# A linear-attention stage with both halves of the tokens interleaved, 32x32 tiles on TensorE, and the mean of the values folded into their weight

## The diff under test

Both halves are written out one beside the other, each with four PSUM banks and tiles of its own, and every engine has one fixed order over both halves. The scores are made by 32x32 tiles: for each sequence of 32 tokens and each pair of heads, 32 rows of keys and 64 columns of queries, where two masked copies of the queries (`qm`) stand in place of `qblk`. The outputs are products of 32x32 against 16 columns, one for each sequence and head. The mask is one of 32 columns (`cm`), and the masked scores of a half are 2048 values in a row instead of 8192. The mean over each head's values is taken out of Wv ahead (`Wvc`), so the steps of `centre` go. The power -0.5 of the variance is taken on GpSimd for 64 values in a row instead of Sqrt on ScalarE and a reciprocal on VectorE. Tanh stands in place of Exp for the routing score. ScalarE copies keys, values and outputs out of PSUM, and the MLP has two pairs of banks for a half instead of four.

```diff
+        xn = [c.xn_late, sb("la_xn1", [P, HT, D])]
...
+        qe = [early[h][:, 0:4 * D].rearrange("p (t h x) -> p t h x", t=HT, h=LH) for h in H]
+        ke = [early[h][:, 4 * D:8 * D].rearrange("p (t h x) -> p t h x", t=HT, h=LH) for h in H]
+        AT = [early[h][:, :].rearrange("p (m r x q) -> p m r x q", m=2, r=4, q=S) for h in H]
+        wide = both("wide", [P, FC * HN])
+        qm = [wide[h][:, 0:4 * HN].rearrange("p (u g n) -> p u g n", u=2, g=CH) for h in H]
+        keT = [wide[h][:, 4 * HN:6 * HN].rearrange("p (g n) -> p g n", g=CH) for h in H]
...
+        B = [[c.bank[4 * h + n] for n in range(4)] for h in H]
+        PS = [c.PS[:, 4 * h:4 * h + 4, :] for h in H]
...
+                def deviation(h):
+                    gp.wait_ge(dve.sem, dve.at[f"mse{h}"])
+                    nc.gpsimd.tensor_tensor(dev[h][:, :], ms[h][:, :], c.mhalf[:, 0:1].to_broadcast([P, HT * LH]), ALU.pow).then_inc(pool.sem, 1)
...
-                with te.Fori(0, 2) as i:
-                    te.wait_ge(dve.sem, dve.after("res1", i - 1))
...
+                def keys_by_features(h):
+                    te.wait_ge(dve.sem, dve.at[f"ke{h}"])
+                    for n, src in ((2, qe), (0, ke)):
+                        if n == 0:
+                            te.wait_ge(act.sem, act.at[f"gate{h}"])
+                        for g in range(CH):
+                            for t in T:
+                                mm = nc.tensor.transpose(B[h][n + g][:, t * P:(t + 1) * P],
+                                                         src[h][:, t, GRP * g:GRP * (g + 1), :].rearrange("p h x -> p (h x)"), ident)
+                        mm.then_inc(pe.sem, 1)
...
+                def scores(h):
+                    te.wait_ge(dve.sem, dve.at[f"keT{h}"])
+                    te.wait_ge(act.sem, act.at[f"keT{h}"])
                     for t in T:
...
-                            for n in range(2):
-                                mm = nc.tensor.matmul(B[2 * g + n][:, :], keT[:, g, t * P:(t + 1) * P],
-                                                      qblk[t % 2][:, g, 4 * n:4 * n + 4, :].rearrange("p h q -> p (h q)"), start=True, stop=True)
...
-                        for h in range(LH):
-                            mm = nc.tensor.matmul(B[4 + t // 2][:, (t % 2) * D + h * LVD:(t % 2) * D + (h + 1) * LVD],
-                                                  AT[t % 2][:, h * P:(h + 1) * P], v[:, t, h * LVD:(h + 1) * LVD], start=True, stop=True)
...
+                            for s in range(TB):
+                                at = t * P + s * S
+                                for r in R:
+                                    rows = slice(r * S, (r + 1) * S)
+                                    mm = nc.tensor.matmul(B[h][r][s * S:(s + 1) * S, t * P + g * 2 * S:t * P + (g + 1) * 2 * S],
+                                                          keT[h][rows, g, at:at + S], qm[h][rows, :, g, at:at + S], start=True, stop=True)
...
+                    for m in range(2):
+                        if m:
+                            te.wait_ge(act.sem, act.at[f"oa{h}"])
+                        for x in range(8):
+                            t, g, n = 2 * m + x // 4, x // 2 % 2, x % 2
+                            for r in R:
+                                head = GRP * g + 2 * r + n
+                                for s in range(TB):
+                                    rows = slice(s * S, (s + 1) * S)
+                                    at = (t % 2) * D + head * LVD
+                                    mm = nc.tensor.matmul(B[h][s][rows, at:at + LVD], AT[h][rows, m, r, x, :],
+                                                          v[h][rows, t, head * LVD:(head + 1) * LVD], start=True, stop=True)
...
+                def hidden(h, f):
+                    if f == 0:
+                        te.wait_ge(dve.sem, dve.at[f"z{h}"])
+                        te.wait_ge(act.sem, act.at[f"z{h}"])
+                    if f >= 2:
+                        te.wait_ge(dve.sem, dve.at[f"p{f-2}_{h}"])
+                    for n, name in enumerate(("L1_attn_w1", "L1_attn_w3")):
...
+                te.wait_ge(folded, 9)
+                te.wait_ge(dve.sem, dve.at["2norm0"])
+                turn(0, 0, xn2[0])
+                values(0)
+                te.wait_ge(dve.sem, dve.at["2norm1"])
+                turn(1, 0, xn2[1])
+                gates(0)
+                values(1)
+                keys_by_features(0)
+                gates(1)
+                scores(0)
+                outputs(0)
+                keys_by_features(1)
+                te.wait_ge(dve.sem, dve.at["yg0"])
+                turn(0, 0, y[0])
+                scores(1)
+                projected(0)
+                outputs(1)
+                te.wait_ge(dve.sem, dve.at["3norm0"])
+                turn(0, 0, xn2[0])
+                hidden(0, 0)
+                te.wait_ge(dve.sem, dve.at["yg1"])
+                turn(1, 0, y[1])
+                hidden(0, 1)
+                projected(1)
+                hidden(0, 2)
+                hidden(0, 3)
+                te.wait_ge(dve.sem, dve.at["3norm1"])
+                turn(1, 0, xn2[1])
+                hidden(0, 4)
+                hidden(0, 5)
+                closing(0)
+                for f in range(FC):
+                    hidden(1, f)
+                closing(1)
...
-                        for r in range(GRP):
-                            op = nc.scalar.mul(qblk[t % 2][:, :, r, :], qeT[:, :, t * P:(t + 1) * P], c.qmask[:, r:r + 1])
...
+                    nc.scalar.activation(qk[h][:, :, 0:P], PS[h][:, :, 0:P], ACT.Silu).then_inc(act.sem, 1)
+                    nc.scalar.copy(qk[h][:, :, P:D], PS[h][:, :, P:D]).then_inc(act.sem, 1)
+                    nc.scalar.copy(v[h][:, :, :], PS[h][:, :, D:2 * D]).then_inc(act.sem, 1)
...
+                    nc.scalar.activation(nabs[h][:, :], nabs[h][:, :], ACT.Tanh, scale=0.5).then_inc(act.sem, 1)
...
+                        op = nc.scalar.mul(qm[h][:, n, 1, :], B[h][3][:, :], pm[:, n:n + 1])
...
+                def outputs(h):
+                    for m, name in enumerate("ab"):
+                        sc.wait_ge(pe.sem, pe.at[f"o{name}{h}"])
+                        for s in range(TB):
+                            rows = slice(s * S, (s + 1) * S)
+                            op = nc.scalar.copy(flat(ao[h][rows, 2 * m:2 * m + 2, :]), B[h][s][rows, :])
                         op.then_inc(act.sem, 1)
...
-                    sc.wait_ge(dve.sem, dve.after("mse", i))
-                    nc.scalar.activation(dev[:, :], ms[:, :], ACT.Sqrt).then_inc(act.sem, 1)
...
+                        sc.wait_ge(act.sem, act.at[f"o{name}{h}"])
+                        nc.scalar.activation(sq[h][:, 2 * m:2 * m + 2, :], ao[h][:, 2 * m:2 * m + 2, :], ACT.Square).then_inc(act.sem, 1)
...
+                    nc.vector.scalar_tensor_tensor(out=by_head(Wvc[:, k, :]), in0=bc(Wvm[:, k, :], 2, LVD), scalar=-1.0 / LVD,
+                                                   in1=by_head(c.w["L1_attn_Wv"][:, k, :]), op0=ALU.mult, op1=ALU.add).then_inc(folded, 1)
...
-                    def centre(n):
-
-                        ve.wait_ge(pe.sem, pe.after("oB" if n else "oA", i))
-                        step(nc.vector.tensor_reduce(mu[:, of(n)], heads(B[4 + n][:, :]), AX_X, ALU.add), f"mu{n}", i)
-                        step(nc.vector.tensor_scalar(mu[:, of(n)], mu[:, of(n)], 1.0 / LVD, None, ALU.mult), f"mus{n}", i)
-                        step(nc.vector.tensor_tensor(heads(two(ao, n)), heads(B[4 + n][:, :]), bc(mu[:, of(n)], 2, LVD), ALU.subtract), f"d{n}", i, False)
...
+                def masked(h):
+                    ve.wait_ge(pe.sem, pe.at[f"A{h}"])
+                    for m, name in enumerate("ab"):
+                        step(nc.vector.tensor_tensor(AT[h][:, m, :, :, :],
+                                                     PS[h][:, :, m * 2 * P:(m + 1) * 2 * P].rearrange("p r (x q) -> p r x q", q=S),
+                                                     cm[:, :].unsqueeze(1).unsqueeze(1).to_broadcast([P, 4, 8, S]), ALU.mult), f"AT{name}{h}", False)
...
+                def scaled(h):
+                    ve.wait_ge(act.sem, act.at[f"sqb{h}"])
+                    step(nc.vector.tensor_reduce(ms[h][:, :], heads(flat(sq[h][:, :, :])), AX_X, ALU.add), f"ms{h}")
+                    step(nc.vector.tensor_scalar(ms[h][:, :], ms[h][:, :], 1.0 / LVD, EPS, ALU.mult, ALU.add), f"mse{h}", False)
+                    ve.wait_ge(pool.sem, pool.at[f"dev{h}"])
+                    step(nc.vector.tensor_tensor(heads(flat(y[h][:, :, :])), heads(flat(ao[h][:, :, :])), bc(dev[h][:, :], 2, LVD), ALU.mult), f"yd{h}")
+                    step(nc.vector.tensor_tensor(y[h][:, :, :], y[h][:, :, :], gate[h][:, :, :], ALU.mult), f"yg{h}", False)
...
+                norms(0)
+                conv(0)
+                norms(1)
+                route(0)
+                conv(1)
+                rope(0)
```

(203 more changed lines are left out.)

336 lines of the change are left out of this document (128 added, 208 removed).

## The computation

```python
def layernorm(x, w, b):
    mu = jnp.mean(x, axis=-1, keepdims=True)
    var = jnp.var(x, axis=-1, keepdims=True)
    return (x - mu) * jax.lax.rsqrt(var + EPS) * w + b
...
residual = x
h = layernorm(x, ln1_w, ln1_b)
h = jnp.transpose(h, (1, 0, 2))
...
h = jax.nn.silu(h_prev * conv_w[:, 0] + h * conv_w[:, 1])
q = jax.nn.silu(h @ Wq)
k = h @ Wk
v = h @ Wv
g = h @ Wg
...
q = rope(q, cos, sin)
k = rope(k, cos, sin)
logits = jnp.einsum('bhld,hdr->bhlr', v, router_w)
scores = jax.nn.softmax(logits, axis=-1)
idx = jnp.argmax(scores, axis=-1)
onehot = jnp.arange(RATIO) == idx[..., None]
masked_scores = jnp.where(onehot, scores, 0.0)
masked_indices = onehot.astype(q.dtype)
sum_indices = jnp.cumsum(masked_indices, axis=2)
norm_score = jnp.where(sum_indices == 0, 0.0, 1.0 / sum_indices)[..., None]
q_exp = q[:, :, :, None, :] * masked_scores[..., None] * norm_score
k_exp = k[:, :, :, None, :] * masked_indices[..., None]
...
qk = jnp.einsum('bhld,bhmd->bhlm', q_exp, k_exp) * HDK ** (-0.5)
causal = jnp.tril(jnp.ones((l, l), qk.dtype))
qk = qk * causal
o = jnp.einsum('bhlm,bhmd->bhld', qk, v)
o = o.transpose(0, 2, 1, 3)
mu = jnp.mean(o, axis=-1, keepdims=True)
var = jnp.var(o, axis=-1, keepdims=True)
o = (o - mu) * jax.lax.rsqrt(var + EPS)
o = jax.nn.silu(g) * o.reshape(b, l, d)
o = o @ Wout
attn_out = jnp.transpose(o, (1, 0, 2)) + residual
h2 = layernorm(attn_out, ln2_w, ln2_b)
mlp_out = jax.nn.silu(h2 @ w1) * (h2 @ w3) @ w2
return mlp_out + attn_out
```

## The kernel as it stood

| | us |
|---|---|
| median of 3 runs | 1427.64 (1426.92 to 1429.93) |
| profiled execution, its own time | 1429.35 |
| its span in the trace | 1427.3 |
| granted TensorE clock, mean of the span | 0.892 |
| PE busy in the span | 1167.0 (82%) |
| DVE busy | 656.7 (46%) |
| ACT busy | 424.0 (30%) |
| POOL busy | 219.6 (15%) |
| first turn of the stage, 1030.40 to 1161.80: PE, DVE, ACT busy; clock | 97.11, 56.07, 25.94; 0.79 |
| second turn, 1161.80 to 1292.50: PE, DVE, ACT busy; clock | 96.22, 56.13, 24.66; 0.79 |

### Profiler output for the unedited kernel

How to read it: one execution, slowest core, us unless ns; L and a number is a source line. 1 busy time by engine, 2 the same in 40 slices (tenths; PEclk the granted TensorE clock), 3 DMA queues, 4 the chain that set the end, 5 groups by cost and what they waited for, 6 DMA issues and landing times. The chain is left out here.

```text
span 1427.3 us, 20960 instructions
## 1 busy us (share of the span) xinstructions
PE 1167.0 (82%) x7010; PEld 834.3 (58%) x7010; DVE 656.7 (46%) x1669; ACT 424.0 (30%) x1097; POOL 219.6 (15%) x325
## 2 busy tenths in 40 slices
PE   5989999996649767579999999999368776778997
PEld 3567667664445444357777777777256354645665
DVE  3266666664331235445555555456444425442131
ACT  0144445443212101134444444345022113111221
POOL 6990000001022011122111111112000100010000
PEclk9899999997769968769999999999668788788999
DMA  7011121151000000210110011101500000000001
GB/s 193 20 53 47 38 59 45 45 170 37 0 0 0 1 3 0 74 34 9 46 46 28 17 45 45 45 0 45 151 0 1 1 0 0 0 0 1 0 0 30
DMA packets 51784, 47.40 MB, mean 33 GB/s; under 512 B 13896, under 2 KB 44272, under 8 KB 51472
## 3 DMA queue, kind: packets, MB, share of 16 engines
q1 hardware_dynamic: 47522, 46.67, 11.2%
q10 hardware_dynamic: 4208, 0.12, 0.2%
HBM read 37.90 MB, written 2.33 MB: 28 GB/s over the span
## 5 line engine op out<-in xcount | busy, mean ns | idle before, releaser
L1693 PE MATMUL banks<-l_kvT,l_QT 128*128 128x257 f32 x408 | 98.4, 390 | 0.0
L1717 PE MATMUL banks<-l_probsT,l_xh 128*128 128x384 f32 x256 | 89.0, 491 | 5.1 <-DVE l_probsT L1973 5.1
L1693 PEld LDWEIGHTS banks<-l_kvT,l_QT 128*128 128x128 f32 x408 | 75.2, 191 | 13.8 <-issue 0.2
L1911 DVE CUSTOM_DVE_ANT_0 l_sco<-banks,l_rkB 128x257 f32<-128x257 f32 x102 | 38.3, 423 | 91.8 <-PE banks L1693 91.8
L596 PE MATMUL banks<-l_ctxT,L_xattn_Wk_sb 128*128 128x256 f32 x288 | 72.4, 394 | 7.6 <-DVE l_v L821 5.7
L604 PE MATMUL banks<-L_xattn_Wv_sb,l_ctxT 128*128 128x256 f32 x280 | 67.8, 385 | 1.9 <-ACTq L47 1.9
L1717 PEld LDWEIGHTS banks<-l_probsT,l_xh 128*128 128x128 f32 x256 | 46.7, 193 | 31.7 <-issue 6.5
L596 PEld LDWEIGHTS banks<-l_ctxT,L_xattn_Wk_sb 128*128 128x128 f32 x288 | 52.2, 191 | 20.7 <-DVE l_v L821 10.1
L737 ACT ACTIVATE l_probs<-banks,l_nmax 128x257 f32<-128x257 f32 x136 | 63.0, 483 | 2.2 <-DVE l_nmax L817 2.2
L2403 PE MATMUL banks<-mo_xnT,moe_W_sb 128*128 128x512 f32 x128 | 60.0, 616 | 2.2 <-DVE mo_xnT L2473 2.2
L2485 DVE SCALAR_TENSOR_TENSOR x_sb<-banks,mo_G,x_sb 128x512 f32 x32 | 22.5, 746 | 81.3 <-PE banks L2425 81.3
(11 more groups left out here) (445 smaller groups left out, 2340.6 us busy)
## 6 DMA issues: line engine op xcount, KB each, us to landing
l_ctxT<-in_ctxT SPq DMA_DIRECT2D x36, 257.0 KB, 2.7
l_ck<-in_ctx SPq DMA_DIRECT2D x36, 256.0 KB, 3.5
moe_W_sb<-in_moe_W SPq DMA_DIRECT2D x2, 2048.0 KB, 14.5
l_qTt<-l_qT SPq DMA_DIRECT2D x10, 384.0 KB, 3.6
l_qt<-l_space SPq DMA_DIRECT2D x10, 256.0 KB, 2.4
L_attn_w_sb<-in_L_attn_w SPq DMA_DIRECT2D x3, 768.0 KB, 7.1
x_sb<-in_x SPq DMA_DIRECT2D x1, 1024.0 KB, 7.9
W<-in_cols SPq DMA_DIRECT2D x1, 1024.0 KB, 11.9
```

The lines of the kernel that those rows point to most:

```text
L1693: mm = nc.tensor.matmul(B[3 + g][:, 0:KEYS], QT[u % 2][:, k, j, 4 * g:4 * g + 4, :].rearrange("p h q -> p (h q)"), kvT[:, j, k, :], start= ...
L1717: mm = nc.tensor.matmul(B[6 + m][:, 0:384], xh[:, n % TB, h, m * XW:m * XW + P], probsT[:, h, :], start=(h == 0), stop=(h == 1))
```

## On the chip

The kernel now needs 4.6% less time.

The changed kernel takes 1360.78 us (median of 4 runs, 1358.1 to 1367.01) against 1427.28 us before (median of 4). The ratio is 0.9539, with an interval of 0.9503 to 0.9576. The profiled execution took 1360.56 us, its span is 1358.5 us.

What follows compares the result with a forecast made beforehand. TensorE's work and its waits along one chain bound the stage; 162 us of work plus 34 us of gaps make 196 us in place of 262. So 1427.6 - 66 = 1362 us, 8 times in 10 between 1345 and 1390.

Steps and rivals of the forecast that it cites:

- most of the gaps close with two halves interleaved: TensorE's waits in the stage: interleaving closes most of the 69 us of gaps, and 34 us remain.
- the small products overlap and follow each other at 20 to 25 ns: Scores and outputs on TensorE: 1536 records at 20 to 25 ns take 31 to 38 us, against 32.6 + 33.2 before.
- the danger that the prediction named: Small tiles don't overlap: at 130 ns 1536 records take 200 us instead of 35, time about 1527 us; chance of slower 0.04.
- the power takes 10.5 us for 64 values and stands bare for about 13 and 10 us: Power on GpSimd: about 10.5 us, with two products before the turn exposing about 13 us for half 0, 10 for half 1.
- 162 us of work and 34 us of gaps make 196: The whole stage: TensorE's work falls from 193 to about 162 us, plus 34 us of gaps, 196 us in place of 262.
- The start (6 us): Start of the stage, where only half 0 is ready: a gap of about 6 us that stays.
- the waits before y (22.3): TensorE's waits behind the power, with two products before the turn: about 13 us for half 0 and 10 for half 1.
- the rest (5): Gaps for the norms in the stage, some 5 us.

## Looking back

### Why the prediction was right, and where its terms were not

The prediction was 1362 us, and 1360.78 us was measured. The main cause of the saving is the interleaving of the halves: with the order alone put back the kernel took 1416.1 us, 55 more. The second is the small tiles with what came with them, and the power on GpSimd takes part of it back. Lengths of the stage in the profiles, from the first turn of the rows to the last addition:

| kernel | stage, us | TensorE busy, us | median of the kernel, us |
|---|---|---|---|
| before | 262.1 | 193.3 | 1427.3 |
| tiles, halves one after the other, root on ScalarE | 234.7 | 156.3 | 1397.4 |
| the same with the power on GpSimd | 255.1 | 155.9 | 1416.1 |
| tiles, halves interleaved, root on ScalarE | 178.5 | 138.1 | 1344.2 |
| the change (interleaved, power) | 198.4 | 142.9 | 1360.8 |
| the change, small products place after place | 255.6 | 209.7 | 1419.5 |

By the stage, tiles with what came with them save 27 us, interleaving 56, and the power costs 20: 63.8 in all. The steps are taken in this order; interleaving the old, large products alone was not run. Of the 56 us, 38 are gaps that closed, and 17 are the same large products at a higher clock: with the root on ScalarE they took 134.1 us with the halves one after the other (mean granted clock 0.73) and 117.5 us interleaved (0.83). The prediction didn't count on that second part.

- That most of the gaps close with two halves interleaved. Right in direction, and shown: with the order alone put back only 7 us of the stage's 63.8 were left, with 99 us of gaps. But 55.5 of the 68.8 us of gaps before still stand in the change, in place of the 34 that were forecast: the change brings new waits with it.
- That the small products overlap and follow each other at 20 to 25 ns. Right: the 1536 records took 30.0 us with their pauses, 19.5 ns each, of which 13.3 are work. With the same products ordered place after place the kernel took 1419.5 us, 58.7 us more: the danger that the prediction named, at a little over a third of its price (165 us). The Trainium skill, "TensorEngine Tiling (Array Packing)", section "Tiling Modes", says that tiles are independent, so that different ones can load weights and multiply in parallel; the traces agree, with 19.5 ns against 39 to 83. In both orders a change of place is also a change of PSUM bank, and the runs don't separate the two.
- That the power takes 10.5 us for 64 values and stands bare for about 13 and 10 us. The price was right, 10.52 us: going up in a straight line from two shorter powers held. TensorE stood 15.25 and 7.02 us before y, 22.3 in place of 23. The sum of the two is nearer than its parts, and not all of it is the power's: with the root on ScalarE the kernel took 1344.2 us, 16.6 less, and the waits were 5.93 us and none, 16.3 less.
- That 162 us of work and 34 us of gaps make 196. The sum was right (198.4), its split was not, and this is the step that failed. TensorE was busy for 142.9 us, 19 less: the small products showed only 20.5 us as busy (14.1 and 6.4) in place of 35, the rest of their 30 us being pauses, and the other products took 122.4 us in place of 127.5. The gaps were 55.5 us, 21 more. The start (6 us), the waits before y (22.3) and the rest (5) were as forecast; what was left out are the hand-overs within a half, where TensorE's order had little or nothing of the other half in between: mask, copies between the parts of the outputs, turned y, z (12.5 us together), and 9.6 us of pauses inside the blocks of small products. The 9.6 us are in part a matter of names, as the forecast pace of 20 to 25 ns had room for them. What cancelled by luck is some 10 us less for the products (5 for the small ones, 5 for the others) and 12.5 us more for the hand-overs.

### What to carry to other kernels

Here one engine was busy for three quarters of a stage, and the rest was one chain of waits. A second independent stream in the same program order was worth more than making the chain's pieces faster, 56 us of the stage against 27, and it brought a higher clock with it. Where a stage looks like this, try it. Small tiles pay when neighbouring instructions use different places of the array, so the loop order is part of the design: the same products cost 30 or 88 us. A small-looking operation (a power of 10.5 us for 64 values a row on GpSimd) stood inside the longest wait once the rest was faster, and put back it saved 16.6 us; price such an operation by the element from shorter ones in the trace.

### What the runs showed of the hardware

- In blocks of small products TensorE ran 197 to 239 records at 9 to 14 ns each and then paused for 1.2 to 2.2 us for nothing that the profile shows. In the stretch from 1060 to 1130 us the instruction queue moved 12 packets with 0.20 MB in all, about 16 KB a packet, and nothing else moved. With the same products ordered place after place, at 39 to 83 ns a record, there were no such pauses. That fits instructions arriving more slowly than TensorE used them; it was not tested. The Trainium skill, "Runtime: NRT & Kernel Launch", section "Instruction fetch mechanics", says that streams are refilled in blocks of 16 KiB and that crossing a boundary is mostly hidden; here the packets have that size, and if the pauses are theirs, it was not hidden.
- The granted clock often fell around long waits: TensorE stood 15.25 us before the turn of y of half 0, and from that turn on Wout took 5.76 us at a mean granted clock of 0.64, so in part at 1.2 GHz; for half 1, behind products without a gap, it took 3.62 us at 1.00 (2.4 GHz). With the root back on ScalarE the wait before the second turn of y was gone, that turn took 1.04 us in place of 1.97 (granted clock 1.00 and 0.50), and eight records of the MLP behind it 3.60 us in place of 5.72 (1.00 and 0.62).
- Gaps are not the whole of it. With the small products ordered place after place TensorE was busy for 82% of the stage, more than the 72% of the change, and the mean granted clock was lower, 0.72 against 0.78; in three blocks of outputs it was busy throughout, 13.27 us each, at a granted clock of 0.50 (1.2 GHz). Why was not tested.
- With the small products ordered place after place, 64 columns took 67 ns a record at a mean granted clock of 0.64 and 83 at 0.50, and 16 columns 39 ns at 0.75 and 52 at 0.50; the records themselves last over 200 ns on average in either kernel, so their length says nothing about their pace.
